# Decoder of four layers: statistics taken a stage earlier, rows routed by one-hot tables, context features split 128 + 64

### What is the reference?

```
for layer in 0..3:
    x = x + mix[layer](norm(x))            # recurrence, long convolution, channel attention, attention
    x = x + context_attention[layer](norm(x), ctx)
    x = x + feed_forward[layer](norm(x))

norm(x)              = (x - mean(x)) / sqrt(var(x) + eps)
context_attention    : q = xn Wq; k = ctx Wk; v = ctx Wv
                       x += softmax(q k^T * scale [clamped in 0, masked in 2]) v Wo
feed_forward[1], [2] : each token goes to its best 2 of 8 experts
                       x += sum over the 2 picks of gate * expert(xn) , plus gate-weighted second biases
```

### What does the change do?

- Each stage that writes `x` takes the batch's `bn_stats` right behind its own addition (`moments`); `layer_norm` only aggregates. The very first norm still takes its own, part by part as the input lands.
- Routed layers: the normalised rows are stored once in order (`rows_x`). While the biases are added, VectorE makes one-hot tables from the slots, and 32 products list for each tile which row it reads and where its result goes. GpSimd then fetches and sends each tile's rows by indirect DMA; the results lie in token order, and eight plain loads bring them back.
- The masked context attention (layer 2) contracts 128 + 64 features; the 64 lie twice, on both halves of the partitions, and pairs of products use one half each. K becomes one job on two banks, V two jobs, one of them for the running batch.
- The last context attention has four key slots and five row slots, freed separately.
- Input and output are moved in four parts.

The core of the diff:

```
+    def moments(self, v, b, of=None):
+        of = self.X if of is None else of
+        return v.bn_stats(self.st[:, bass.ds(6 * b, 6)], of[:, bass.ds(b * D, D)])
...
                 def moments(h):
                     cols = slice(h * HB, (h + 1) * HB)
-                    for b in range(h * HB, (h + 1) * HB):
-                        last = v.bn_stats(st[:, 6 * b:6 * b + 6], src[:, b * D:(b + 1) * D])
-                    ch.link(last)
+                    if x_in is not None:
+                        for b in range(h * HB, (h + 1) * HB):
+                            if b % (B // len(x_in)) == 0:
+                                v.wait_ge(*x_in[b // (B // len(x_in))].at(16))
+                            last = k.moments(v, b)
+                        ch.link(last)
...
# add_second_biases, routed layers: VectorE and TensorE
+                    ch.link(v.tensor_tensor(past[:, :, :], along(chosen, most),
+                                            marks.unsqueeze(1).broadcast_to([T, picks, most]), ALU.is_ge))
+                    ch.link(v.tensor_reduce(rest[:, :], past[:, :, :], AX.X, ALU.add))
...
+                    for w in range(2):
+                        last = v.tensor_tensor(owned[:, :, w, :], past[:, :, 0:most - 1],
+                                               along(ids[:, w * picks:(w + 1) * picks], most - 1), ALU.mult)
...
+                def places(c):
+                    at = slice(c * part, (c + 1) * part)
+                    v.tensor_tensor(place[:, at, :], along(rest[:, at], KT),
+                                    ranks.unsqueeze(1).broadcast_to([T, part, KT]), ALU.is_equal).then_inc(
+                                        s["rg_hot"].sem, 1)
...
+                def list_rows(c):
+                    pe.wait_ge(*s["rg_hot"].at(c + 1))
+                    for n in range(c * part, (c + 1) * part):
+                        last = pe.matmul(k.ps[0:KT, 6, 0:2 * (most - 1)], place[:, n, :],
+                                         owned[:, n, :, :].rearrange("p w q -> p (w q)"), start=(n == 0),
+                                         stop=(n == picks - 1))
...
# expert_tiles
-                    sp.dma_start(xs[:, u, :], rows_in[bass.ds(t * KT, KT), :]).then_inc(x_in[u].sem, 16)
-                    sp.dma_start(rows_out[bass.ds(t * KT, KT), :], y[:, u, :]).then_inc(y_out[u].sem, 16)
+                def fetch(t):
+                    g.wait_ge(*s["rg_turned"].at(t - 1))
+                    g.indirect_dma_start(xs[:, t % 2, :], None, k.rows_x[:, :],
+                                         bass.IndirectOffsetOnAxis(ap=route.rows[:, 0, t:t + 1], axis=0)).then_inc(
+                                             x_in[t % 2].sem, 16)
+                def send(t):
+                    g.wait_ge(*s["rg_y"].at(t + 1))
+                    g.indirect_dma_start(k.rows_y[:, :],
+                                         bass.IndirectOffsetOnAxis(ap=route.rows[:, 1, t:t + 1], axis=0),
+                                         y[:, t % 2, :], None).then_inc(y_out[t % 2].sem, 16)
...
# gather_results
-                        g.indirect_dma_start(got[:, b % ring, n * D:(n + 1) * D], None, rows[:, :],
-                                             bass.IndirectOffsetOnAxis(ap=route.slot[:, n, b:b + 1], axis=0)
-                                             ).then_inc(into[b % ring].sem, 16)
+                    eng.dma_start(got[:, q * per:(q + 1) * per, :, :], rows[:, q * per:(q + 1) * per, :, :]).then_inc(
+                        into[q % 4].sem, 16)
...
# context_attention, masked
+        places = {(0, "a"): ("K", 0), (0, "b"): ("V", 2), (1, "a"): ("O", 0), (1, "b"): ("Q", 0), (3, "b"): ("V", 0)}
...
+                if kind == "K" and paired:
+                    for c in range(C):
+                        pe.matmul(k.ps[:, bank + c, 0:S2], wk[:, 0, c * KP:(c + 1) * KP], src[:, u, 0, :], start=True,
+                                  stop=False)
+                    for c in range(C):
+                        rows = slice(64 * c, 64 * c + 64)
+                        last = pe.matmul(k.ps[:, bank + c, 0:S2], wk[rows, 1, c * KP:(c + 1) * KP], src[rows, u, 1, :],
+                                         start=False, stop=True)
...
# sub_l3_xattn
-            for b in range(SLOTS, B):
-                sp.wait_ge(*summed.at(b - SLOTS + 1))
-                load(sp, b)
+            for b in range(KS, B):
+                sp.wait_ge(*scored.at(b - KS + 1))
+                load_keys(sp, b)
+                if b + 1 < B:
+                    sp.wait_ge(*summed.at(b + 1 - RS + 1))
+                    load_rows(sp, b + 1)
...
# feed_forward, last layer
+                    for g in range(G):
+                        sp.wait_ge(*added.at((experts - 1) * B + (g + 1) * GB))
+                        sp.dma_start(out[g * GB:(g + 1) * GB, :, :].rearrange("b t d -> t b d"),
+                                     k.X[:, g * GB * D:(g + 1) * GB * D].rearrange("t (b d) -> t b d", b=GB)).then_inc(
+                                         k["x_out"].sem, 16)
```

More of the change, by code:

```diff
@@ L421, in _ @@
                                                    ALU.add).then_inc(added.sem, 1)
+                    if experts == 1:
+                        for j in range(GB):
+                            v.wait_ge(*added.at(t * GB + j + 1))
+                            last = k.moments(v, g * GB + j)
         n = experts * G
@@ L536, in add_second_biases, with biases @@
         gT = k.tile(ctx, "gates_turned", [n_g, B, T], F32)
+        if route is not None:
+            picks, part = PICKS * B, PICKS * B // 4
+            most = route.tiles + 2
+            sb = lambda n, sh: k.tile(ctx, n, sh, F32)
+            past, rest, place = sb("past", [T, picks, most]), sb("rest", [T, picks]), sb("place", [T, picks, KT])
+            owned = sb("owned", [T, picks, 2, most - 1])
+            chosen = route.pick[:, :, :].rearrange("p n b -> p (n b)")
+            spare = k.tile(ctx, "spare", [KT, most - 1], F32)
+            marks, ranks, ids, spares = consts
+            along = lambda ap, n: ap.unsqueeze(2).broadcast_to([T, ap.shape[1], n])
         with k.nc.Block(no_gpsimd_drain=True) as block:
-            if meanwhile is not None:
-                block.gpsimd(meanwhile)
             @block.tensor
             def _(pe):
-                pe.wait_ge(*k["gs_copied"].at(1))
+                def biases(i):
+                    b = 2 * i
+                    pe.wait_ge(*s["gt_ev"].at(b // 4 + 1))
+                    pe.wait_ge(*s["gb_added"].at(i - 1))
+                    for j in range(2):
+                        last = pe.matmul(k.ps[0:T, 4 + i % 2, j * D:(j + 1) * D], gT[:, b + j, :], b2, start=True,
+                                         stop=True)
+                    last.then_inc(s["gb_mm"].sem, 1)
+                def list_rows(c):
[4 more added lines that the diff above has]
+                                         stop=(n == picks - 1))
+                    last.then_inc(s["rg_listed"].sem, 1)
+                pe.wait_ge(*s["gs_copied"].at(1))
                 for q in range(B // 4):
@@ L547, in _ @@
                                             k.ident[0:T, 0:T])
[L548 to L555, removed]
+                    last.then_inc(s["gt_tr"].sem, 1)
+                for i in range(4):
+                    biases(i)
+                for c in range(4):
+                    if route is not None:
+                        list_rows(c)
+                    if c < 2:
+                        biases(4 + 2 * c)
+                        biases(5 + 2 * c)
             @block.scalar
@@ L567, in _, with add @@
[L567 to L571, removed]
+                ch = Chain(v, s["vec_step"])
+                def add(i):
+                    b = 2 * i
+                    v.wait_ge(*s["gb_mm"].at(i + 1))
+                    v.tensor_tensor(k.X[:, b * D:(b + 2) * D], k.ps[0:T, 4 + i % 2, 0:2 * D],
+                                    k.X[:, b * D:(b + 2) * D], ALU.add).then_inc(s["gb_added"].sem, 1)
@@ new lines, in _ @@
+                v.tensor_copy(gs[:, :, :], g3).then_inc(s["gs_copied"].sem, 1)
+                if route is None:
+                    for i in range(B // 2):
+                        add(i)
+                else:
+                    own_tiles()
+                    add(0)
+                    add(1)
+                    own_rows()
+                    for c in range(4):
+                        places(c)
+                        if c < 3:
+                            add(2 + 2 * c)
+                            add(3 + 2 * c)
+                    v.wait_ge(*s["rg_listed"].at(4))
+                    listed = k.ps[0:KT, 6, 0:2 * (most - 1)].rearrange("p (w q) -> p w q", w=2)
+                    ch.link(v.scalar_tensor_tensor(spare[:, :], listed[:, 1, :], 0.0, spares, ALU.is_equal, ALU.mult))
+                    v.tensor_copy(route.rows[:, 0, :], listed[:, 0, :])
```

(82 more changed lines are left out.)

270 lines of the change are left out of this document (177 added, 93 removed).

### What does the profiler show before the change?

How to read it: one execution, slowest core, us unless ns; L and a number is a source line. 1 busy time by engine, 2 the same in 40 slices (tenths; PEclk the granted TensorE clock), 3 DMA queues, 4 the chain that set the end, 5 groups by cost and what they waited for, 6 DMA issues and landing times. The chain is left out here.

```text
span 3471.7 us, 57030 instructions
## 1 busy us (share of the span) xinstructions
PE 2742.4 (79%) x18341; PEld 1973.1 (57%) x18342; DVE 1504.5 (43%) x3582; ACT 1278.5 (37%) x3781; POOL 870.4 (25%) x557
## 2 busy tenths in 40 slices
PE   6554999778786899998399377988848992987798
PEld 2343677545463555554299244666627992865465
DVE  5676888722623333334222484555440004552311
ACT  1322777621531123333022123666613331861111
POOL 2342455400001022222300362444430005320000
PEclk8776999879888999998599687999958996998899
DMA  3000000000330000001276301000035552003000
GB/s 108 1 1 22 17 13 13 6 25 14 77 74 25 33 13 12 12 11 53 84 236 234 108 0 39 12 13 13 5 137 173 181 181 86 1 29 87 26 24 21
DMA packets 116639, 192.75 MB, mean 56 GB/s; under 512 B 57715, under 2 KB 91714, under 8 KB 104754
## 3 DMA queue, kind: packets, MB, share of 16 engines
q1 hardware_dynamic: 105634, 171.84, 15.6%
q0 software_dynamic: 6144, 14.69, 1.4%
q10 hardware_dynamic: 4752, 4.85, 0.4%
HBM read 167.92 MB, written 23.43 MB: 55 GB/s over the span
## 5 line engine op out<-in xcount | busy, mean ns | idle before, releaser
L1177 POOL TENSOR_TENSOR L_xattn_p<-L_xattn_p,L_xattn_ri 112x1500 f32<-112x1500 f32 (+1 forms) x192 | 435.8, 2270 | 655.0 <-DVE L_xattn_ri L1380 655.0
L1307 ACT ACTIVATE L_xattn_pT<-ps 125x448 f32<-125x448 f32 (+1 forms) x576 | 254.9, 476 | 385.6 <-PE ps L1227 385.2
L1319 ACT ACTIVATE L_xattn_p<-L_xattn_sa,L_xattn_ng 112x375 f32<-112x375 f32 x512 | 304.8, 598 | 68.6 <-DVE L_xattn_ng L1409 48.5
L1227 PEld LDWEIGHTS ps<-ident,L_xattn_p 112*125 112x125 f32 x1920 | 259.9, 191 | 88.6 <-issue 19.6
L1227 PE MATMUL ps<-ident,L_xattn_p 112*125 112x112 f32 x1920 | 284.6, 279 | 14.7 <-POOL L_xattn_p L1177 8.8
L270 PE MATMUL ps<-ident,ln_xn 112*128 112x112 f32 x416 | 99.0, 399 | 241.4 <-DVE ln_xn L239 222.9
L884 PE MATMUL ps<-L_ffn_xsT,L_ffn_w 128*128 128x128 f32 x2240 | 267.5, 279 | 11.3 <-issue 10.0
L884 PEld LDWEIGHTS ps<-L_ffn_xsT,L_ffn_w 128*128 128x128 f32 x2240 | 266.6, 195 | 15.9 <-issue 12.5
L259 POOL TENSOR_TENSOR ln_rstd<-ln_tmp,ln_half 112x8 f32<-112x8 f32 x26 | 45.8, 1763 | 793.8 <-DVE ln_tmp L212 602.8
L270 PEld LDWEIGHTS ps<-ident,ln_xn 112*128 112x128 f32 x416 | 67.1, 211 | 274.0 <-issue 246.1
L1199 PE MATMUL ps<-L_xattn_pack,L_xattn_src 97*125 97x256 f32 (+3 forms) x576 | 198.4, 468 | 30.5 <-DVE L_xattn_v L1359 29.9
(11 more groups left out here) (378 smaller groups left out, 5069.7 us busy)
## 6 DMA issues: line engine op xcount, KB each, us to landing
L_ffn_w<-in_L_ffn_experts SPq DMA_DIRECT2D x74, 1024.0 KB, 5.1
L_xattn_src<-in_ctx SPq DMA_DIRECT2D x48, 281.2 KB, 2.9
L_attn_toeplitz<-L_attn_h SPq DMA_DIRECT2D x4, 3136.0 KB, 23.4
L_ffn_xs<-rows_in SPq DMA_DIRECT2D x74, 128.0 KB, 2.2
rows_out<-L_ffn_y SPq DMA_DIRECT2D x70, 128.0 KB, 2.3
L_ffn_weights<-in_L_ffn_experts SPq DMA_DIRECT2D x8, 1028.0 KB, 14.7
rows_in<-zeros ACTq DMA_DIRECT2D x1, 4736.0 KB, 27.2
L_xattn_keys<-in_ctx SPq DMA_DIRECT2D x16, 281.2 KB, 3.0
```

What stands on the lines that cost most here:

```text
L1177: g.tensor_tensor(P[:, m % 4, :, :], P[:, m % 4, :, :], ri[:, m % 4, :].unsqueeze(2).broadcast_to([T, W, S2]), ALU.mult).then_inc(s["prob_ ...
L1227: last = pe.transpose(turned(t)[:, j * T:(j + 1) * T], P[:, m % 4, j, kc * KW:(kc + 1) * KW], k.ident[0:T, 0:T])
L1307: act.activation(PT[:, m % 4, kc, :, :].rearrange("p h t -> p (h t)"), turned(t), ACT.Copy).then_inc(s["pt_ev_a"].sem, 1)
L1319: last = act.activation(P[:, n % 4, j, :], at, ACT.Exp, bias=ng[:, n % 4, j:j + 1], scale=-1.0 if mask else 1.0, accum_out=rs[:, n % 4, j: ...
```

### What were the times without the change?

| what | us |
|---|---|
| median of three runs | 3467.72 (3465.84 to 3471.27) |
| the profiled execution's own time | 3473.44 |
| its span | 3471.7 |
| TensorE busy in the span | 2742.4 (79%) |
| VectorE busy | 1504.5 (43%) |
| GpSimd busy | 870.4 (25%) |
| mean granted TensorE clock | 0.88 of full speed |
| load of `x`, issue to landing | 10.4 |
| store of the output, issue to landing | 7.9 |
| last context attention: TensorE idle before the scores, until the keys landed | 20.4 |

### What did the forecast say?

TensorE was taken to bound the attention and expert stages, with waits for VectorE or GpSimd between them. Gains of 160 us less 14 given back made about 3320 us, predicted between 3275 and 3375.

### What happened to the run time?

The kernel now needs 3.5% less time.

| | before | after |
|---|---|---|
| median us of four runs | 3468.26 | 3345.69 (3342.87 to 3348.89) |
| ratio, with its 95% interval | | 0.9646 [0.963, 0.9663] |
| mean granted clock | 0.880 | 0.893 |

What follows compares the result with a forecast made beforehand.

Steps and rivals of the forecast that it cites:

- statistics taken in the stage in front: Twelve norms gain 4.2 us each, 50; the last statistic returns 6, leaving 44; statistics in the clamped attention give back 4.
- routing, gather and tiles of two layers: Routed layers: 36 us gained before the expert tiles, 38 at the gather; 10 given back for rows arriving late.
- masked attention, 128 + 64 features: Layer 2's masked context attention: overlapping 64-row halves save 26 us, new waits at the shared bank keep 6; gain 20.
- last context attention, own slots: Last context attention: of 20.4 us that TensorE waits for keys, 14 go.
- input and output in parts: Program's start and end: moving input and output in parts gains 8 us.
- a statistic behind the addition costs almost nothing where it lands: Stages writing x: moved statistics cost only 6 us for the last statistic and 4 in the clamped attention.
- the listing and the first fetch: Routing before expert tiles: tables about 18 us, listing 4, first fetch 5, instead of 44.7; gain 18 a layer.
- The gather: Behind the expert tiles: 43 us with TensorE idle becomes about 24, set by VectorE's additions and statistics; gain 38.
- Late rows: Expert tiles: rows fetched by GpSimd beside 1 MB of weights each; some arrive late, giving back 10 us.
- its other side, 3490 us: Expert tiles: every fetch 2.6 us late, 70 tiles lose 182 us, time 3490 us; chance of any slower result 0.03.

### Why the total held and the norms did not

The forecast was a sum of 146 us for all parts together; 122.6 were gained. The shares, by putting back one part at a time:

| part | forecast | measured |
|---|---|---|
| statistics taken in the stage in front | 40 | 9 |
| routing, gather and tiles of two layers | 64 | 42 (46.6 in its stages) |
| masked attention, 128 + 64 features | 20 | 19 (20.2 in its stage; one run) |
| last context attention, own slots | 14 | 33 (29.3 in its stage; one run) |
| input and output in parts | 8 | not run alone; by the traces 3.6 and 4.6 |

The four measured shares sum to 103. The parts overlap: with the old routing kept, the two routed stages still gained 6.1 and 6.4 us (349.8 to 343.7, 406.8 to 400.4), which the moved statistics explain, while with the new routing the move is worth 1.6 and -1.6 there. These 12.5 us are in no single share. The last stage, which holds the output, gained 7.8 us: 4.6 at its end, where 4.1 us pass from the last addition to the end of the run and 8.7 did before, and 1.7 at its norm, by what it loses with every norm's own statistics back. With the 12.5 us, and with 4.6 at the output and 3.6 at the input as the traces show them, the shares come to 124. That so rough a sum meets the 122.6 is partly chance.

That the total fell inside the range of 3275 to 3375 us is partly luck too: norms and routing brought 53 us less than their terms, and the last context attention 19 more.

**The main cause of the gain: stretches in which TensorE stood idle became short or went.** Its busy time even rose, from 2742.4 to 2768.8 us, in a span 126 us shorter; the largest part is the routing with its gather, then the waits for keys in the last context attention, then the masked products. With only the routing put back the kernel took 3387.63 us, with only the three slots 3378.84, with only the unpaired products 3364.4, against 3345.69 with all.

**The step that failed: that a statistic behind the addition costs almost nothing where it lands.** The prediction took 4.2 us from each norm and paid 4 back in the clamped attention and 6 for the last statistics. The first half is right: behind the first gather 2.6 us pass from the aggregation to the first normalised tile, where in the norm in front of the first routing 7.0 passed from the first statistic. The cost is where the statistics land, above all where the addition stands in a loop between VectorE and TensorE. With the statistics taken out of only the first output projection and the clamped attention, the kernel took 3332.22 us, 13.5 less than with them; with them out of every stage, 3354.5. So the move gains 22 us in the ten other norms, where 42 less 6 had been forecast, and loses 13.5 in these two stages. In the projection two statistics, 0.74 us together, stand between an addition and the product that TensorE waits for, and the granted clock falls from 0.92 to 0.71 with the longer gaps (12.2 us of idle time in the stretch, 7.9 without the statistics), which makes TensorE's share of the trip longer too. The Trainium skill, "TensorE: Matmul & The Clock Gate", section "HAM oscillation — how this bites in real kernels", says that gaps in TensorE's work bring its clock down in the middle of a kernel; this trace agrees, with 0.92 against 0.71 for the same 83 weight loads.

In the gather, too, the statistics stand on the path: once plain loads bring the rows, VectorE works from 1928.5 to 1948.5 us without a pause, so the sixteen statistics between its additions cost there what the norm gains: with every norm's own statistics back the two routed stages changed by 1.6 us up and 1.6 us down.

**Routing: right in direction, the listing and the first fetch mis-sized.** The prediction gave 18 us to VectorE's one-hot tables, 4 to the 32 products that list the rows and 5 to the first fetch, and so 18 us of gain a layer in front of the expert tiles. From the copy of the gates, with which this block starts in both kernels, to the first transposed rows of layer 1, 45.5 us passed before and 43.2 after: 2.3 us gained. The listing took 14.5 us, in a stretch with a granted clock of 0.50, in turns with the bias products, and TensorE had no pause from the first of them to the last; tables, biases and listing together took 33.4 us where 22 had been forecast. The first rows then came 9.7 us later, not 5, and 7.3 of these are the first fetch from issue to landing. With 24 of the 32 products left out the two stages became 7.8 and 7.2 us shorter, until VectorE's tables set the end. Counted from the norm's power the rows are transposed 5.1 us earlier; 1.6 of these are the norm's, whose second half takes no statistics any more. Another 4.6 us came from something that the forecast did not count: the kernel before left TensorE idle for 5.10 us between the first transposes and the first product, the kernel after 0.47; why, no run shows. The gather went from 43 to 27 us, 16 where 19 were forecast.

**Late rows: the feared cost did not come.** The prediction gave back 10 us for rows that arrive late beside the weights, and its other side, 3490 us, rested on a delay of 2.6 us in each of 70 tiles. TensorE is 94% busy through the tiles of layer 1 and 96% through those of layer 2, as before. The 72 fetches landed 2.8 us after their issue in the median and 7.3 at most, and TensorE waited for only two of them, 18.7 us in all: the first of each layer (9.71 and 8.98 us).

**Last context attention: right cause, half the size.** The prediction counted 14 of the 20.4 us that TensorE waited for keys. All of the waits went, and products behind them had been slow as well: with three slots the score products of five of the sixteen batches took 1.69 to 2.84 us, with own slots 1.43 in every batch, and the stretch's granted clock was 0.87 and 0.95. 2.84 and 1.43 us are the two levels of 1.2 and 2.4 GHz in the same products. Without the waits the engine mostly kept to the higher one, so 11.2 us of busy time went along with 17.8 of idle time.

**Masked attention: held.** 20 were forecast; the kernel without the pairs took 18.7 us more. The 64-row pairs took 0.90 us against 1.53 for full ones, and the wait of 1.25 us between K's two chunks went; waits for the copy of K that are left come to 10.4 us, 15.9 before.

**The start: a loss that was not seen.** The input in four parts was to gain, and the first norm's power came 2.8 us later than before, at 23.7 us. ScalarE's queue at the start, and VectorE's first statistic, in the kernel after:

```profile
7.06 0.45 ACTq L3368 DMA_DIRECT2D rows_y<-zeros  x1
7.55 11.98 ACTq L3371 DMA_DIRECT2D rows_x<-zeros  x1
20.04 2.71 DVE L122 BATCH_NORM_STATS2 st<-X 112x6 f32<-112x256 f32 x8 [13.01 <-PEq L3358]
```

The second issue, of one row of zeros, holds ScalarE for 11.98 us behind the large fill of 3712 KB, and VectorE, ScalarE and SyncE start their next work at 20.0 us, right behind it. In the kernel with the old routing, which has no such row, the first statistic waits only for the input:

```profile
6.91 0.46 ACTq L3283 DMA_DIRECT2D rows_in<-zeros  x1
11.32 2.96 DVE L122 BATCH_NORM_STATS2 st<-X 112x6 f32<-112x256 f32 x8 [4.44 <-DMA X<-in_x]
```

and its first normalised tile comes at 20.63 us instead of 27.05 (24.26 before). So, read from the traces, the input in parts would gain 3.6 us, and the row of zeros takes 6.4. No kernel with that row alone moved was run.

**What stays open.** Layer 0's last stage (166.8 to 163.7 us) and layer 1's attention (197.1 to 194.0) became 3 us shorter and kept most of that with every norm's own statistics put back (164.4 and 194.3), so the move is not the main cause there; what is, no run shows, and with unchanged code these two stages lay between 163.2 and 165.0 and between 194.0 and 196.1 us. The shares of the input and of the output were not measured by themselves.

### What carries over to other kernels?

A small operation moved off one path must be placed on another, so look at the loop that it lands in: where its new engine waits anyway it is free, and in a round trip between two engines it is paid in every trip, in the clock as well. Price small products by rows at the clock that the stretch really grants, beside the work that shares the engine there. A wait removed in front of TensorE can be worth more than its own length, as here, where 29 us went with 19.7 us of waits: it is so when the products behind it stood at the lower clock level.

### What did the runs show of the hardware?

- An issue on ScalarE's queue took 11.98 us for a transfer of one row behind one of 3712 KB on the same queue, where an issue in front of it took 0.45 us. That the fill in front is what holds it is read from the trace alone.
- The same score products of a batch took up to 2.84 us behind waits for keys and 1.43 us without, so that 29 us went with 19.7 us of waits.
- TensorE worked without a pause for 21.7 us, on the bias and listing products, at a granted clock of 0.50.
- GpSimd's indirect fetch of a tile's 128 rows held GpSimd 0.97 us in the median and landed 2.8 us after its issue (2.6 to 7.3); with one fetch a tile, the tiles kept their pace.
